# A message-passing layer on one core: edge stage regrouped by whole steps, source rows spread by TensorE, zero stores chained

## The edit

- POOL: the ring `xs` grows from 32 to 40 batches (its last eight slots first hold temporaries of the opening stage, so that gathers into them wait for `lists_ready`), 160 columns are gathered before the first scatter, and the other 231 gathers are spread evenly over the first 362 scatters (T - 1 - DRAIN * TB = 362) instead of four after every four. The ring `scaled` grows from 2 to 4 batches.
- SP: each zero store waits for the landing of the one before it (`ZERO_AHEAD` is the length of `agg_zeroed`, 1). The start rows of `src` and `dst` are loaded in pieces of 128, 112 and 15 partitions.
- The high parts of the source numbers no longer go through device memory and a broadcast load for each batch (`highq`, 128 KB): a one-hot matmul spreads a row over the partitions in a bank, and ACT copies it to `highq`.
- PE picks both digits at once: 28 matmuls of 256 columns a batch for 56 of 128, in two halves (banks 0 and 1) with separate semaphores.
- The stages of a batch are further apart: within one step DVE works on five batches, message two steps behind, sum four; ACT weighs three steps behind and writes `scaled` five behind.
- The first block of `agg_scratch` in the node stage is loaded in four pieces, and the first `xn` loads are released six batches earlier.

```diff
-    XS = 32
+    XS = 40
     HQ = 4
-    EA_TAIL = 14
-    assert XS % HQ == 0 and (BATCHES - EA_TAIL) * TB <= LAST_P
+    SR = 4
+    DR = 4
+    TEMPS = 8
+    DRAIN = 7
+    XN_FREE = 20
...
+        ZERO_FIRST = 8
+        ZERO_AHEAD = len(agg_zeroed)
+        ZERO_DMAS = BLOCKS + 2
...
+            sp.dma_start(src_x[:, 0:LAST_P], bass.AP(src.tensor, 0, [[T, P], [1, LAST_P]])).then_inc(src_in, 16)
+            sp.wait_ge(src_padded, 1)
+            sp.dma_start(src_x[0:ROWS, LAST_P:T], bass.AP(src.tensor, LAST_P, [[T, ROWS], [1, T - LAST_P]])
                          ).then_inc(src_in, 16)
+            sp.dma_start(src_x[ROWS:P - 1, LAST_P:T],
+                         bass.AP(src.tensor, ROWS * T + LAST_P, [[T, P - 1 - ROWS], [1, T - LAST_P]])).then_inc(src_in, 16)
 
             sp.wait_ge(zero_set, 1)
 
             def zero(first, last):
+                for k in range(first, min(last, BLOCKS)):
+                    c, w = k * BN, min(BN, NPP - k * BN)
+                    need(sp, agg_zeroed[k % ZERO_AHEAD], 16 * (k // ZERO_AHEAD))
+                    sp.dma_start(ag_main[:, c:c + w, :], zeros[:, 0:w, :]).then_inc(agg_zeroed[k % ZERO_AHEAD], 16)
+
+            zero(0, 2)
...
+            zero(2, ZERO_FIRST)
...
-            def high_load(b, s):
-                need(sp, picks_ready, b - HQ + 1)
-                apart(sp, sp_passed)
-                sp.dma_start(highq[:, s, :],
-                             high_d[bass.ds(at(b * W), W)].rearrange("(o c) -> o c", o=1).partition_broadcast(P)
-                             ).then_inc(highq_in[s], 16)
...
             zero(ZERO_FIRST, BLOCKS)
+            sp.dma_start(agg_d[NPP * P:N, :], zeros[0:NREM, 0, :]).then_inc(agg_zeroed[BLOCKS % ZERO_AHEAD], 16)
+            sp.dma_start(agg_d[N:N + P, :], zeros[:, 0, :]).then_inc(agg_zeroed[(BLOCKS + 1) % ZERO_AHEAD], 16)
+            for b in range(2, BATCHES):
+                edge_loads(b)
...
+            sp.wait_ge(msg_ready, BATCHES - XN_FREE)
             for B in range(XR):
                 load_block(xn, B, x, x_main, B, xn_in[B])
             sp.wait_ge(fin_added, 16)
+            for h in range(SPB):
+                sp.dma_start(ag[:, 0, h * TB:(h + 1) * TB, :], ag_main[:, h * TB:(h + 1) * TB, :]).then_inc(ag_first[h], 16)
...
+                if b == XS - TEMPS and j == 0:
+                    pool.wait_ge(lists_ready, 1)
...
-                                        in_=scaled[:, b % 2, j, :], in_offset=None,
-                                        bounds_check=N - 1, oob_is_err=False).then_inc(scattered[b % 2], 16)
-
-            pool.wait_ge(src_in, 32)
+                                        in_=scaled[:, b % SR, j, :], in_offset=None,
+                                        bounds_check=N - 1, oob_is_err=False).then_inc(scattered[b % SR], 16)
+
+            pool.wait_ge(src_in, 48)
             ahead = XS * TB
             for t in range(ahead):
                 gather(t)
-            pool.wait_ge(agg_zeroed, ZERO_DMAS * 16)
-            pool.wait_ge(lists_ready, 1)
+            for k in range(ZERO_AHEAD):
+                pool.wait_ge(agg_zeroed[k], 16 * len(range(k, ZERO_DMAS, ZERO_AHEAD)))
+            beside = T - 1 - DRAIN * TB
             for t in range(T - 1):
                 scatter(t)
-                if t % TB == TB - 1:
-                    for g in range(ahead + t - TB + 1, min(ahead + t + 1, T)):
-                        gather(g)
-
-            for s in range(2):
-                pool.wait_ge(scattered[s], 16 * sum(plain(b) for b in range(s, BATCHES, 2)))
+                for g in range(t * (T - ahead) // beside, (t + 1) * (T - ahead) // beside):
+                    if ahead + g < T:
+                        gather(ahead + g)
...
+            def spread_high(b, q):
+                act.wait_ge(high_spread, at(b + 1))
+                need(act, picks_ready, b - HQ + 1)
+                act.activation(highq[:, q, :], ps[2][:, :], ACT.Copy).then_inc(highq_ready, 1)
...
             def edge_step(b, u):
-                s, r = u % 2, (u - 1) % 2
                 if live(b, BATCHES):
                     act.wait_ge(eaT_done, at(b + 1))
                     need(act, h_done, b - 1)
-                    act.activation(eaT[:, s, :], ps[2][0:ED, :], ACT.Copy).then_inc(eaT_ready, 1)
-                if live(b - 1, BATCHES):
-                    act.wait_ge(msg_ready, at(b))
-                    act.wait_ge(ds_ready, at(b))
-                    need(act, summed, (b - 2) * TB)
+                    act.activation(eaT[:, u % 2, :], ps[2][0:ED, :], ACT.Copy).then_inc(eaT_ready, 1)
+                m, r = b - 3, (u - 3) % 2
+                if live(m, BATCHES):
+                    act.wait_ge(msg_ready, at(m + 1))
+                    act.wait_ge(ds_ready, at(m + 1))
+                    need(act, summed, (m - 1) * TB)
                     for j in range(TB):
                         last = act.activation(ps[6 + r][:, j * P:(j + 1) * P], msg[:, r, j, :], ACT.Copy,
                                               scale=ds[:, r, j:j + 1])
                     last.then_inc(weighed, 1)
+                if live(b + 2, BATCHES):
+                    spread_high(b + 2, (u + 2) % HQ)
                 if live(b, BATCHES):
-                    act.wait_ge(deg_ready, at(b + 1))
-                    act.activation(ds[:, s, :], deg[:, s, :], ACT.Sqrt).then_inc(ds_ready, 1)
                     act.wait_ge(h_done, at(b + 1))
                     need(act, m_done, b - 1)
-                    act.activation(he[:, s, :], ps[3][:, :], ACT.Relu, bias=b1e_c[:, 0:1]).then_inc(h_ready, 1)
-                if live(b - 1, BATCHES):
-                    need(act, scattered[r], (b - 1) // 2 * 16 * TB)
-                    for j in range(plain(b - 1) if isinstance(b, int) else TB):
-                        t = (b - 1) * TB + j
+                    act.activation(he[:, u % 2, :], ps[3][:, :], ACT.Relu, bias=b1e_c[:, 0:1]).then_inc(h_ready, 1)
+                m, r = b - 2, (u - 2) % 2
+                if live(m, BATCHES):
+                    act.wait_ge(deg_ready, at(m + 1))
+                    act.activation(ds[:, r, :], deg[:, (u - 2) % DR, :], ACT.Sqrt).then_inc(ds_ready, 1)
+                m, r, q = b - 5, (u - 5) % 2, (u - 5) % SR
+                if live(m, BATCHES):
+                    need(act, scattered[q], m // SR * 16 * TB)
+                    for j in range(plain(m) if isinstance(m, int) else TB):
+                        t = m * TB + j
                         act.wait_ge(summed, at(t + 1))
-                        act.activation(scaled[:, r, j, :], sums[:, r, j, :], ACT.Copy, scale=dd[:, bass.ds(at(t), 1)]
+                        act.activation(scaled[:, q, j, :], sums[:, r, j, :], ACT.Copy, scale=dd[:, bass.ds(at(t), 1)]
                                        ).then_inc(scaled_ready, 1)
...
+            for b in range(BATCHES + 4):
+                picking, found, mixed, adding = b + 1 < BATCHES, 0 <= b - 1 < BATCHES, 0 <= b - 2 < BATCHES, b >= 4
+                if picking:
+                    dve.wait_ge(highq_ready, b + 2)
+                    need(dve, second_counted, b)
+                for c in range(HCH):
+                    if picking:
+                        column = pick_column((b + 1) % 2, (b + 1) % HQ, c)
+                        if c == HCH - 1:
+                            column.then_inc(picks_ready, 1)
+                    if found:
+                        if c == 0:
+                            degree(b - 1, 2)
+                        if c == 1:
+                            degree(b - 1, 3).then_inc(deg_picked, 1)
+                        if c == 2:
+                            floor_degrees(b - 1)
+                        if c == 3:
+                            invert_degrees(b - 1)
+                    if b < BATCHES:
+                        if c == 4:
+                            degree(b, 0)
+                        if c == 5:
+                            degree(b, 1).then_inc(first_picked, 1)
+                    if adding and 2 <= c < 2 + TB and (b - 4) * TB + c - 2 < T:
+                        sum_tile(b - 4, c - 2)
+                    if mixed and c == HCH - 1:
+                        messages(b - 2)
...
+            def spread_high(b):
+                need(pe, highq_ready, b)
+                pe.matmul(ps[2][:, :], ident_h[0:BATCHES, bass.ds(at(b), 1)].to_broadcast([BATCHES, P]), high_b[:, :],
+                          start=True, stop=True).then_inc(high_spread, 1)
...
-            def pick_counts(b, s, j):
-
-                if j == 0:
-                    pe.wait_ge(picks_ready, at(b + 1))
-                    need(pe, deg_picked, b - 1)
-                for c in range(HCH):
-                    for d in range(2):
-                        last = pe.matmul(ps[s][:, j * P:(j + 1) * P], picks[:, s, c, j * P:(j + 1) * P],
-                                         digits[:, d, c * P:(c + 1) * P], start=c + d == 0,
```

(210 more changed lines are left out.)

183 lines of the change are left out of this document (49 added, 134 removed).

## The program it belongs to

```python
def _L0_gnn_ref(x, edge_index, edge_attr, W1n, b1n, W2n, b2n, W1e, b1e, W2e, b2e, gin_eps, rms_w):
    src, dst = (edge_index[0], edge_index[1])
    n = x.shape[0]
    deg = jnp.maximum(jnp.zeros((n,), x.dtype).at[dst].add(1.0), 1.0)
    edge_weight = (deg[src] * deg[dst]) ** (-DEG_POWER)
    edge_msg = jax.nn.relu(edge_attr @ W1e + b1e) @ W2e + b2e
    messages = (x[src] + edge_msg) * edge_weight[:, None]
    agg = jax.ops.segment_sum(messages, dst, num_segments=n)
    combined = (1.0 + gin_eps) * x + agg
    h = jax.nn.relu(combined @ W1n + b1n) @ W2n + b2n
    out = h + x
    out = out * jax.lax.rsqrt(jnp.mean(out * out, axis=-1, keepdims=True) + RMS_EPS) * rms_w
    return out
edge_index = jnp.stack([src, dst])
x = _layernorm(x + _L0_gnn_ref(x, edge_index, edge_attr, W1n, b1n, W2n, b2n, W1e, b1e, W2e, b2e, gin_eps, rms_w), axis=-1)
```

## Where the time went without the edit

| | before |
|---|---|
| median of 3 runs | 1735.86 us (1733.79 to 1736.06) |
| the profiled execution | 1734.46 us |
| its span in the trace | 1732.7 us |
| granted TensorE clock, mean | 0.938 of full speed |
| busy: PE, DVE, ACT, POOL | 1353.1, 1244.7, 1059.5, 1310.6 us |

### Profiler output for the unedited kernel

The page is one execution under the profiler, slowest core; times in us unless marked ns, Lnnn a source line. Parts: engine busy times, 40 slices in busy tenths (PEclk is TensorE's granted clock), DMA queues, the critical chain, the costliest instruction groups (busy, mean ns, idle before and its releaser), DMA issues. The chain is left out here.

```text
span 1732.7 us, 43105 instructions
## 1 busy us (share of the span) xinstructions
PE 1353.1 (78%) x11315; PEld 1050.5 (61%) x11484; DVE 1244.7 (72%) x4440; ACT 1059.5 (61%) x3879; POOL 1310.6 (76%) x2171
## 2 busy tenths in 40 slices
PE   4998676666666666666677787599999999999992
PEld 2555555555555555555556666477777777777772
DVE  5999764555555554455556667289999999999996
ACT  4996333333333333333344544389999999999995
POOL 5777677777777777777765555359898988989898
PEclk9998898898998989888999999799999999999997
DMA  6799222222222222222221111535667676676763
GB/s 272 283 409 406 89 76 71 69 67 68 68 71 67 70 68 72 69 69 68 68 63 59 57 60 61 209 143 219 254 255 279 250 270 256 253 279 249 270 234 142
DMA packets 83039, 275.63 MB, mean 159 GB/s; under 512 B 19111, under 2 KB 46301, under 8 KB 58397
## 3 DMA queue, kind: packets, MB, share of 16 engines
q1 hardware_dynamic: 57422, 231.16, 36.1%
q0 software_dynamic: 25136, 43.60, 8.3%
q10 hardware_dynamic: 414, 0.20, 0.0%
HBM read 154.37 MB, written 128.22 MB: 163 GB/s over the span
## 5 line engine op out<-in xcount | busy, mean ns | idle before, releaser
L546 POOL DMA_INDIRECT agg_scratch<-scaled,sca_i x390 | 387.0, 992 | 194.0 <-issue 105.0
L1035 PE MATMUL bank<-digits,picks 128*128 128x128 f16 x5488 | 385.2, 229 | 168.1 <-DVE picks L777 161.7
L1035 PEld LDWEIGHTS bank<-digits,picks 128*128 128x128 f16 x5488 | 342.4, 103 | 280.7 <-DVE picks L777 187.1
L539 POOL DMA_INDIRECT xs<-in_x,src_x x391 | 388.5, 993 | 132.4 <-issue 105.7
L665 ACT ACTIVATE scaled<-sums,dd 128x128 f32<-128x128 f32 x390 | 124.3, 390 | 371.2 <-DMA agg_scratch<-scaled,sca_i 370.7
L579 POOL TENSOR_SCALAR xsc<-xn,rms 128x128 f32<-128x128 f32 x784 | 277.9, 372 | 88.9 <-issue 41.6
L878 DVE SCALAR_TENSOR_TENSOR sums<-sums,cont,bank 128x128 f32<-128x128 f32 x391 | 132.4, 339 | 234.1 <-ACT bank L651 231.9
L591 POOL TENSOR_SCALAR on<-z,neg_mean,rstd 128x128 f32<-128x128 f32 x588 | 254.4, 442 | 0.0
L777 DVE TENSOR_SCALAR picks<-highq,high_no 128x512 f16<-128x512 f16 x686 | 249.2, 377 | 0.0
L1091 PEld LDWEIGHTS bank<-w2n,hn 128*128 128x128 f32 x1568 | 205.8, 191 | 70.5 <-issue 64.6
L705 ACT ACTIVATE squares<-res 128x128 f32<-128x128 f32 x784 | 231.9, 307 | 0.0
(11 more groups left out here) (153 smaller groups left out, 2301.8 us busy)
## 6 DMA issues: line engine op xcount, KB each, us to landing
agg_scratch<-zeros SPq DMA_DIRECT2D x48, 1024.0 KB
xn<-in_x SPq DMA_DIRECT2D x48, 1024.0 KB, 8.8
ag<-agg_scratch SPq DMA_DIRECT2D x48, 1024.0 KB, 6.8
out<-on SPq DMA_DIRECT2D x48, 1024.0 KB, 4.9
highq<-src_high_scratch SPq DMA_DIRECT2D x98, 128.0 KB, 3.3
ea<-in_edge_attr SPq DMA_DIRECT2D x97, 127.0 KB
xs<-in_x,src_x POOLq DMA_INDIRECT x391, 3.7
agg_scratch<-scaled,sca_i POOLq DMA_INDIRECT x390, 3.3
```

The lines of the kernel that those rows point to most:

```text
L539: pool.indirect_dma_start(out=xs[:, b % XS, j, :], out_offset=None, in_=x, in_offset=bass.IndirectOffsetOnAxis(ap=src_x[:, t:t + 1], axis= ...
L546: pool.indirect_dma_start(out=agg_rows, out_offset=bass.IndirectOffsetOnAxis(ap=sca_i[:, t:t + 1], axis=0), in_=scaled[:, b % 2, j, :], in ...
L1035: last = pe.matmul(ps[s][:, j * P:(j + 1) * P], picks[:, s, c, j * P:(j + 1) * P], digits[:, d, c * P:(c + 1) * P], start=c + d == 0, stop ...
```

## Forecast, written ahead of the run

The prediction took POOL's descriptor jobs to bound the edge stage: last scatter 55 us sooner, perhaps 3 us from the node stage's first load, 1736 - 58 = 1678, lowered to 1674 us for quicker lone stores; range 1642 to 1712.

## Measured

The edit saved 3.3% of the run time.

The changed kernel takes 1678.0 us (median of 8 runs, 1676.29 to 1680.14), the kernel before on the same chips 1735.63 us (1733.78 to 1738.08). The ratio is 0.967, with a 95% interval of 0.9659 to 0.968.

What follows compares the result with a forecast made beforehand.

Steps and rivals of the forecast that it cites:

- POOL sets the edge stage, 1.30 us a scatter and 1.28 us a gather: Edge stage: POOL sets the time while it has both kinds to issue, at 1.30 us a scatter, 1.28 us a gather.
- 390 scatters and 231 gathers at 803 us: Edge stage after the change: from 247 us POOL needs 803 us, last scatter at 1050 to 1055 us.
- 65 us of POOL's time are idle before, and go: End of the old edge stage: 909 us hold 844 us of POOL's work; the some 65 us idle are removed.
- The spreading of the gathers is what takes the idle time away, and the quicker compute is off the path: Edge stage: spread gathers give POOL 8.5 us a batch against compute's 7.6; quicker compute matters only in the last seven batches.
- The wide pick matmuls make compute quicker: Edge-stage compute: wider matmuls, with lost broadcast loads and wider spacing, make compute quicker; no separate size given.
- The first scatter waits for the landing of the last zero store, at 247 us: Edge stage start: 48 chained 1 MB zero stores at 4.9 us, 235 us from about 10 us, hold back the first scatter.
- The 160 gathers, put at 225 us: Before the first scatter: the 160 gathers are done at about 225 us, ahead of the last zero store's landing.
- The node stage is as before, less 3 us for its first load: Node stage: itself unchanged; the split first load gives perhaps 3 us.
- the forecast saving of 58 us: Whole kernel: 1736 - 58 is 1678 us, set to 1674 as a lone store may land a little quicker.
- the last scatter came 62 us sooner instead of 55: End of the edge stage: last scatter forecast at 1050 to 1055 us instead of 1108, 55 us sooner.

Runs made afterwards that it cites:

- the two early first scatters: Changed kernel with up to four zero stores in flight, 1654.1 us; changed kernel with edge loads of batches 2 to 6 between zero stores 42 to 47, 1653.77 us.

## Afterwards

### Why the prediction came out right

The main cause of the outcome: in the edge stage POOL's 1.3 us descriptor jobs set the time, and in the kernel before POOL stood still for about 66 us in the stage's last quarter, when its gathers had run out and four scatters (5.2 us) waited for a batch of compute (7.6 us). After the change that standstill is 0.2 us. With the gathers alone spread evenly, and nothing else, the kernel took 1684.9 us where the kernel before took 1733.0 us on the same chip, a ratio of 0.972; the whole change has 0.967, so that everything else in it adds about 9 us.

- **POOL sets the edge stage, 1.30 us a scatter and 1.28 us a gather.** Right. The prediction put 390 scatters and 231 gathers at 803 us; they took 809.4 us, as a job costs 1.30 us on average when gathers and scatters alternate.
- **65 us of POOL's time are idle before, and go.** Right: 66 us before, of which 62.5 us are waits for ACT's `scaled`, and 0.2 us after.
- **The spreading of the gathers is what takes the idle time away, and the quicker compute is off the path.** Half right, and the place where the reasoning was too narrow. Either is nearly enough alone. With the spreading undone and the new compute kept, the kernel took 1673.6 us, no more than the whole change: compute at 5.98 us a batch falls behind POOL's 5.15 us by only 0.8 us, and the batches of `scaled` that lay ready covered the first 18 of the last 40, so that POOL stood still for 10.7 us. With the spreading alone it took 1684.9 us. The gain is one amount of idle time that two parts of the change each remove, so their single gains must not be added.
- **The wide pick matmuls make compute quicker.** Hardly. With 56 narrow ones for 28 wide ones the pace was 6.05 us for 5.98 us a batch. The columns streamed are the same, and the weight loads they save ran beside the matmuls: the Trainium skill says so of this engine ("TensorE: Matmul & The Clock Gate", Step-by-step: what each phase is for), that the next tile's weights load while this tile's matmul runs, and the trace agrees, with no gap between 28 narrow matmuls in 1.66 us and weight loads busy for 49.9 of the 60 us in which the matmuls were busy for 59.4. The same page (Back-to-back issue gap) gives about 81 ns as the sustained spacing at 128 columns; here it is 59 ns, and the measurement decides.
- **The first scatter waits for the landing of the last zero store, at 247 us.** It came at 237 us, near enough, but by luck, for the reason was wrong. Two errors had opposite signs: a lone 1 MB store takes 4.06 us, not the 4.9 us of a store among loads in the node stage, so all were issued by 207 us; but the edge loads of batch 2 and later stood behind them in SP's program, PE waited 23.2 us for them, and the stages of a batch then took 25 us to fill. With five edge loads moved between the last zero stores, and these still one at a time, the first scatter came at 216.9 us and the kernel took 1653.8 us. (The 160 gathers, put at 225 us, were over at 215 us, since the first began at 4.8 us for 17.9 us.) Which instruction stands behind a chained one in the same queue was not asked.
- **The node stage is as before, less 3 us for its first load.** The piecewise load did bring the first `ag` transpose from 8.2 to 6.2 us behind the last scatter, but only 0.8 us of it arrives at the last output store. The trace offers a reason that no run tested: PE had been idle for 31.1 us (13.0 before), its granted clock had stood at 0.50 (0.51 before), and in the first 10 us of its work it was 0.67 (0.78 before).
- **5.1 us were lost where the prediction had no term:** between the issue of the last output store and the end of the span, see below. The total came within 1 us of the forecast saving of 58 us partly because misses cancel: the last scatter came 62 us sooner instead of 55, and of that the end of the span took 5 us back, and the node stage gave 2 us less than expected.

### What to carry to other kernels

When one in-order engine issues two kinds of work, and only one of them depends on compute, spread the free kind over the whole stage, as late as the buffers allow: that one reordering was worth 48 us here, where compute was slower than four scatters by 2.4 us a batch. Where compute was slower by only 0.8 us, and more batches lay ready, the order made no difference to the time. Two remedies for the same idle time do not add up; ask what is left of one when the other is in place. And when transfers are chained by waits in a queue, look at what stands behind the chain in the same queue: putting five small loads between the last stores gave another 22 to 24 us.

### What was not expected

- The end of the span lies 3.6 us behind the issue of the last output store in the kernel before, and 8.7 us behind it in the changed kernel, though that store lands 3.2 us after its issue in both. Nothing in the trace is busy in the rest. In the other runs it was 9.0 us (only the gathers spread), 8.7 us twice (the two early first scatters), and 4.4 us twice (gathers bunched again). So it follows the order of the gathers in all the traces, 3.6 to 4.4 us where they go four after four and 8.7 to 9.0 us where they are spread, whatever the compute, the rings and the zero stores are; the one-line reordering of the kernel before moves it from 3.6 to 9.0 us. By what means the order in the edge stage acts on the end of the span stays open. It is why the bunched order, 2.4 us later at its last output store, has the shorter span (1673.2 us for 1675.2), and it is a price of some 5 us of the spread order that the 48 us already contain.
- Gathers and scatters in turn cost POOL 1.301 us a job, four after four 1.286 us, both with the changed compute (833.13 - 237.87 us for 463 jobs, 1008.50 - 236.97 us for 593).
- The first gather starts at 4.8 us for 17.9 us before. `src_x` came in as one transfer of 127 partitions before, and now as pieces of 128, 112 and 15. The Trainium skill ("DMA: Bandwidth & Descriptors", Why a DMA increments its semaphore by 16 and not by 1) has it that a transfer of 127 partitions goes to one of the 16 DMA engines, one of 128 to all; the 13 us fit it, though no run here changed this alone. By the figures of that page (Anatomy of one DMA, for transfers issued by GpSimd) a 1 MB transfer would be estimated at 2.0 + 2.4 = 4.4 us; the chained stores from SP took 4.06 us.
